# A graph kernel's third stage: ScalarE copies two blocks of x into PSUM for each group, VectorE adds from there, and two transposes share a bank

## What was changed

Before, VectorE's both_ends read four SBUF tiles: XDb and HB, then XSb and Y. Now ScalarE copies the group's part of XSb and XDb (128x256 float32 each) into one bank of PSUM, pL, at the end of the step before (lift), and VectorE's two additions read one operand from pL and the other from SBUF. To free that bank, the transposed rows of the targets (pH) are put into the bank of the messages' inputs (pCat): TensorE transposes the targets only after ScalarE has copied pCat away, and ScalarE copies them after normalizing the next group instead of before.

```diff
--- before.py
+++ after.py
@@ -262,7 +262,9 @@
         pT, pZ, pO = ((ps[:, 2 * q, :], ps[:, 2 * q + 1, :]) for q in range(3))
         pD = ps[:, 6, 0:TILES * D]
         pB = ps[:, 7, 0:D]
-        pCat, pC, pH, pR, pM, pX = (ps[:, q, :] for q in range(6))
+        pCat, pC, pL, pR, pM, pX = (ps[:, q, :] for q in range(6))
+        pH = pCat
+        pL = pL.rearrange("p (h k f) -> p h k f", h=2, f=D)
         pM2 = pR.rearrange("p (k f) -> p k f", f=P)[:, :, 0:D]
         pF = ps[:, 6:8, :].rearrange("p b (k n) -> p (b k) n", n=256)
 
@@ -304,6 +306,7 @@
         back_done, scaled, moments_read, var_in, var_ready, spread_ready, msT_done, msT_ready, final_done = (
             sem(t + "_3") for t in ("back_done", "scaled", "moments_read", "var_in", "var_ready", "spread_ready",
                                     "msT_done", "msT_ready", "final_done"))
+        lifted = sem("lifted_3")
         final_order, out_ready, ones_set = (sem(t + "_3") for t in ("final_order", "out_ready", "ones_set"))
 
         block = ctx.enter_context(nc.Block())
@@ -785,6 +788,9 @@
                 for k in range(TILES):
                     ins = T(pCat[:, k:GROUP:TILES], cat[b % 2][:, q * TILES + k, :], ident[:, :])
                 ins.then_inc(catT_done, 1)
+
+            def targets(j):
+                pe.wait_ge(catT_ready, j + 1)
                 for k in range(TILES):
                     ins = T(pH[0:D, k * P:(k + 1) * P], hd[j % 2][:, k, :], ident[:, :])
                 ins.then_inc(hdT_done, 1)
@@ -816,6 +822,7 @@
                 if i >= 6:
                     finals(i - 6)
                 if 2 <= i < G + 2:
+                    targets(i - 2)
                     messages(i - 2)
                 if 5 <= i < G + 5:
                     spread(i - 5)
@@ -936,6 +943,15 @@
                             scale=rstd3[i % 2][:, t:t + 1])
                 ins.then_inc(h_ready3, 1)
 
+            def lift(i):
+
+                b, q = divmod(i, BATCH)
+                part = slice(q * TILES, (q + 1) * TILES)
+                act.wait_ge(xb_loaded[b % XB_N], 48 * (b // XB_N + 1))
+                need(act, summed, i)
+                A(pL[:, 0, :, :], XSb[b % XB_N][:, part, 0:D], ACT.Copy)
+                A(pL[:, 1, :, :], XDb[b % XB_N][:, part, :], ACT.Copy).then_inc(lifted, 1)
+
             def squares_in(j):
 
                 act.wait_ge(msg_done, j + 1)
@@ -968,6 +986,7 @@
                 need(act, final_done, j - 1)
                 A(msT[j % 2][:, :], pM[:, :], ACT.Copy).then_inc(msT_ready, 1)
 
+            lift(0)
             for i in range(G + 6):
                 if 3 <= i < G + 3:
                     squares_in(i - 3)
@@ -979,10 +998,14 @@
                     inputs(i - 2)
                 if 1 <= i <= G:
                     normal3(i - 1)
+                if 2 <= i < G + 2:
+                    targets(i - 2)
                 if i < G:
                     root3(i)
                 if 4 <= i < G + 4:
                     spread_root(i - 4)
+                if i + 1 < G:
+                    lift(i + 1)
 
 
         @block.vector
@@ -1260,10 +1283,10 @@
             def both_ends(i):
                 b, q = divmod(i, BATCH)
                 part = slice(q * TILES, (q + 1) * TILES)
-                dve.wait_ge(xb_loaded[b % XB_N], 48 * (b // XB_N + 1))
-                V.tensor_tensor(x2[i % X2_N][:, TILES:, :], XDb[b % XB_N][:, part, :], HB[b % XB_N][:, part, :], ALU.add)
+                dve.wait_ge(lifted, i + 1)
+                V.tensor_tensor(x2[i % X2_N][:, TILES:, :], pL[:, 1, :, :], HB[b % XB_N][:, part, :], ALU.add)
                 dve.wait_ge(hop2_gathered[i % Y_N], 16 * all_sources(i % Y_N) + 64 * (i // Y_N + 1))
-                V.tensor_tensor(x2[i % X2_N][:, 0:TILES, :], XSb[b % XB_N][:, part, 0:D], Y[i % Y_N][:, :, :],
+                V.tensor_tensor(x2[i % X2_N][:, 0:TILES, :], pL[:, 0, :, :], Y[i % Y_N][:, :, :],
                                 ALU.add).then_inc(summed, 1)
 
             def halves3(i):
```

## The computation

```python
h = relu(layernorm(x));  x = x + L0(h)     # two graph convolutions
h = relu(layernorm(x));  x = x + L1(h)     # mean, min, max, std of messages by dst, 3 scalers
# L0: y = segment_sum((v @ W1)[src], dst) + b1; relu; the same again with W2, b2
# L1: m = concat(x[dst], x[src], edge_attr @ W_e + b_e) @ W_pre + b_pre
#     agg = segment mean, min, max, std of m;  out = concat(x, agg, agg*s1, agg*s2) @ W_post @ W_lin
```

## The kernel as it stood

| what | value |
|---|---|
| time, median of 3 runs | 2487.47 us (2487.0 to 2487.97) |
| the profiled execution: its time, its span | 2487.02 us, 2484.7 us |
| busy over the span: PE, DVE, ACT, POOL | 78%, 68%, 52%, 76% |
| third stage, first gather of Y issued | 1480.67 us |
| last scatter of the program issued | 2482.01 us |
| busy from 2100 to 2200 us: PE, DVE, ACT, POOL | 84.4, 70.6, 68.3, 76.2 us |
| mean granted TensorE clock from 2100 to 2200 us | 0.93 |
| ScalarE ACTIVATE over 128x256 float32, mean | 411 ns |
| gap between two GpSimd indirect DMAs, "issue" | 0.30 us |

### Profiler output for the unedited kernel

How to read it: one execution, slowest core, us unless ns; L and a number is a source line. 1 busy time by engine, 2 the same in 40 slices (tenths; PEclk the granted TensorE clock), 3 DMA queues, 4 the chain that set the end, 5 groups by cost and what they waited for, 6 DMA issues and landing times. The chain is left out here.

```text
span 2484.7 us, 36490 instructions
## 1 busy us (share of the span) xinstructions
PE 1945.9 (78%) x8910; PEld 1515.0 (61%) x8910; DVE 1677.6 (68%) x7419; ACT 1286.8 (52%) x3671; POOL 1884.5 (76%) x1970
## 2 busy tenths in 40 slices
PE   3899100999999974999898937998787878787875
PEld 1222100777777763777777725887676767676765
DVE  4999411777777753666666618998686867677773
ACT  0000231777777752444444418887576767676752
POOL 7777777777777777777777777777777777777777
PEclk9999555555555555555555558999898989898988
DMA  6421895455554552474444334344342424333210
GB/s 133 134 55 52 305 407 181 120 150 153 143 150 142 142 152 69 124 218 116 116 117 121 106 96 112 119 125 116 85 124 78 124 80 121 84 117 84 78 36 20
DMA packets 236520, 310.77 MB, mean 125 GB/s; under 512 B 120880, under 2 KB 164055, under 8 KB 236310
## 3 DMA queue, kind: packets, MB, share of 16 engines
q1 hardware_dynamic: 134302, 194.49, 24.0%
q0 software_dynamic: 62720, 61.82, 12.1%
q10 hardware_dynamic: 39288, 52.13, 6.3%
HBM read 194.26 MB, written 116.75 MB: 125 GB/s over the span
## 5 line engine op out<-in xcount | busy, mean ns | idle before, releaser
L560 POOL DMA_INDIRECT out_dram<-xdrow,sidx_i x392 | 386.3, 986 | 119.4 <-issue 117.9
L556 POOL DMA_INDIRECT Y<-hop,slots_i x392 | 377.4, 963 | 119.5 <-issue 118.8
L556 POOL DMA_INDIRECT XS<-hop,slots_i x392 | 370.0, 944 | 119.5 <-issue 115.5
L556 POOL DMA_INDIRECT XS<-xaug_d,src_i x392 | 369.9, 944 | 119.5 <-issue 116.4
L556 POOL DMA_INDIRECT xdrow<-in_x_dram,dst_i x360 | 347.9, 966 | 109.7 <-issue 109.7
L655 PEld LDWEIGHTS ps<-w,S 65*128 65x128 f32 x1568 | 385.5, 330 | 0.2
L655 PE MATMUL ps<-w,S 65*128 65x64 f32 x1568 | 382.1, 422 | 0.0
L1225 DVE TENSOR_TENSOR_SCAN S<-kp,S,ps 64x512 f32<-64x512 bf16 x194 | 244.9, 1263 | 182.3 <-PE ps L740 182.3
L895 ACT ACTIVATE h<-XD,shift,rstd 128x64 f32<-128x64 f32 x784 | 278.6, 428 | 0.0
L655 PE MATMUL ps<-f_xn,r 128*128 128x192 f32 x784 | 251.9, 403 | 4.1 <-DVE t L1325 3.3
L655 PE MATMUL ps<-w_pair,dT 128*128 128x128 f32 x784 | 239.5, 461 | 0.0
(11 more groups left out here) (229 smaller groups left out, 3955.0 us busy)
## 6 DMA issues: line engine op xcount, KB each, us to landing
xaug_d<-xa ACTq DMA_DIRECT2D x48, 520.0 KB, 11.5
XD<-in_x_dram SPq DMA_DIRECT2D x48, 512.0 KB, 5.0
hop<-zb SPq DMA_DIRECT2D x48, 512.0 KB
out_dram<-XD SPq DMA_DIRECT2D x48, 512.0 KB, 5.4
masks<-masks_d SPq DMA_DIRECT2D x24, 1024.0 KB
xl<-in_x_dram ACTq DMA_DIRECT2D x36, 512.0 KB, 9.6
xsrc_d<-XS SPq DMA_DIRECT2D x24, 520.0 KB, 5.3
XSb<-xsrc_d SPq DMA_DIRECT2D x24, 520.0 KB, 4.0
```

The source lines that it names most:

```text
L556: pool.indirect_dma_start(dest, None, table, bass.IndirectOffsetOnAxis(ap=index.bitcast(U32), axis=0)).then_inc(done, 16)
L560: pool.indirect_dma_start(table, bass.IndirectOffsetOnAxis(ap=index.bitcast(U32), axis=0), source, None, bounds_check=N - 1, oob_is_err=Fa ...
```

## Forecast, written ahead of the run

GpSimd was taken to bound the third stage. Of 15.3 us DMA excess, 3 for turns and perhaps 2 for rounding left about 10; final keeps perhaps 2, so about 8 goes: 2479.5 us, range 2476 to 2485.5.

## On the chip

New time over old: 0.9968, so close to no change.

The changed kernel takes 2478.81 us against 2486.4 us for the kernel before on the same chip: 7.6 us less, a ratio of 0.9968 with a 95% interval of 0.9958 to 0.9978. The profiled execution's span goes from 2484.7 to 2476.9 us.

A forecast was written before the change was run, and what follows sets the result against it.

The forecast's parts named there:

- What bounds the stage: Third stage: GpSimd's own issue of 784 indirect DMAs bounds it; work moved between VectorE, ScalarE and TensorE earns nothing by itself.
- About 10 us of contention: Third stage: of 15.3 us DMA excess over undisturbed durations, about 10 us comes from VectorE additions with two SBUF operands.
- 3 us for the turns between gathers and scatters: First DMAs after each turn run long without any VectorE addition near: estimated 0.13 us in each of 24 rounds.
- 2 us left by final's own addition: final's addition of t0 and t2 keeps two SBUF operands and still causes perhaps 2 us of contention.
- 8 us removed: Third stage: giving both additions of both_ends a PSUM operand removes about 8 us of GpSimd's DMA time.
- ScalarE's two copies hide: ScalarE gets two copies of about 0.41 us a group in the third stage, which add no time.
- The growth of VectorE's step: VectorE's step of about 7.8 us may grow to 8.3 to 8.9, below GpSimd's 10.2 us a group.
- The reordered transposes: TensorE's later transposes of the targets hide in VectorE's wait for gathered rows; no separate size was given.
- The way to end slower: Longer hand-overs between ScalarE, TensorE and VectorE make a step 10.5 us, about 2515 us total; slower given 0.04.
- The rival reading: Reordering shifts the steps so fewer DMAs meet an addition, giving part or all of 7.6 us; no chance given.

## Afterwards

### Why the prediction was right

The main cause is this: an addition of VectorE with both operands in SBUF holds up an indirect DMA that GpSimd begins meanwhile, and GpSimd's indirect DMAs follow each other without a gap but their issue through the whole third stage. Giving the additions one operand in PSUM takes the hold-up away: with only the SBUF operands put back into the changed kernel, all its other parts kept, it took 2486.8 us, against 2486.7 for the kernel before and 2478.8 for the changed one.

- What bounds the stage: GpSimd, and not VectorE, ScalarE or TensorE. Right. In both kernels nearly all of the 119.4 and 119.5 us of idle time ahead of its gathers and scatters is its own issue. Tripling the additions in the changed kernel added work to VectorE on every step and the kernel took 2476.4 us, not more.
- About 10 us of contention in the kernel before. Right. Over the undisturbed 0.944 us a gather and 0.972 a scatter, its 784 DMAs had an excess of 12.6 us. Outside the first two DMAs of each run of gathers or scatters it was 7.29 us, all of it in DMAs that began inside additions of two SBUF operands. The first two of each run had 5.35 us, of which 2.67 remain where no DMA is held up (in the changed kernel with tripled additions). That makes 7.29 + 2.68 = 9.97 us.
- 3 us for the turns between gathers and scatters, which no change of VectorE removes: 2.7 us, 0.12 us in each of 22 rounds where 0.13 in each of 24 was estimated.
- 2 us left by final's own addition of two SBUF tiles (t0 and t2): 1.6 us, and 0.4 more in the first two DMAs of the runs. In the kernel before, DMAs begun inside it had 1.2 us of excess in all, and in the changed kernel 2.1, so about 1 us of the 9.2 us that the two changed additions had cost came back there, as other DMAs now met it.
- 8 us removed: the gathers and scatters together lost 8.1 us (377.4 to 371.8 and 386.3 to 383.8), and the time 7.6.
- ScalarE's two copies hide: right, and they took 0.37 us each and not 0.41. The growth of VectorE's step was put too high: about 7.8 us was to become 8.3 to 8.9, and it went from 7.85 to 7.99 us on average, its wait for gathered rows taken off. Both lie below GpSimd's 10.2, so this miss did not touch the time.
- The reordered transposes cost nothing and bring nothing: alone on the kernel before, with no copies into PSUM, they gave 2486.7 us against 2486.69.
- The way to end slower, hand-overs between the engines that lengthen a step past 10.2 us, did not come near: VectorE still waited 125 of 600 us for gathered rows.

The rival reading was that the new pace of the steps lets fewer DMAs meet an addition. It fell: 75 DMAs began inside an addition of both_ends after the change, 82 before, but 1 was more than 30 ns above the undisturbed duration, against 69. And the kernel with the new pace and the SBUF operands put back had no gain.

The Trainium skill, SBUF — State Buffer, section "Who interferes with whom", says that a VectorE instruction with two SBUF inputs contends with a GpSimd instruction that reads SBUF, and that one with at most one SBUF input, outside its two-port modes, does not. This case agrees with both: 69 of 82 DMAs long with two SBUF operands, 1 of 75 with one of them in PSUM. What the DMA reads is not in the trace; its index tile, sidx_i or slots_i, lies in SBUF.

### What to carry to other kernels

Where GpSimd's indirect DMAs bound a stage, look at the spread of their durations and at what VectorE runs when the long ones begin: an elementwise operation of two SBUF tiles can be what lengthens them, though VectorE itself has time to spare. If ScalarE is not the bound, it can bring one operand into PSUM; here 0.73 us of ScalarE a group, off the path, bought 0.08 us a group on it, and only the operand's place mattered. Expect no more than the excess over the undisturbed duration, summed over all DMAs, less what other such operations will still cause.

### What the runs showed of the hardware

- The hold-up obeys a simple rule. Outside the first two DMAs of each run of gathers or scatters, 325 DMAs were more than 30 ns above the undisturbed duration and began inside an addition of two SBUF operands, over five of the kernels (the changed kernel with tripled additions has none). Their excess was the time left of the addition at the DMA's start, less 0.127 us (0.117 to 0.131 for all 325, where two additions overlap counted to the end of the second). In the changed kernel with the SBUF operands put back, one gather began 0.17 us into an addition of 0.43 us, with 0.26 us left, and took 1.08 us: 0.944 + 0.26 - 0.127. No DMA with less than 0.15 us of the addition left was lengthened by over 30 ns, 88 cases in the six kernels. It looks as if the DMA needed something that the addition holds about 0.127 us after its start, and only then. What it does at that moment no trace shows.
- At the other end of the addition there is an exception: 27 DMAs that began within its first 0.05 us were not lengthened. The addition was, and ended 0.454 to 0.458 us after the DMA's start, up to 0.50 us after its own, against 0.42 us as a rule.
- An addition with two SBUF operands that begins 0.1 us or more into the DMA mostly does no harm to either: in the changed kernel one began 0.15 us after a gather, which kept its 0.94 us, and took 0.43 us itself. The Trainium skill, SBUF — State Buffer, section "SBUF: two separate sides", calls the shared ports an exclusive lock: of a GpSimd operation that reads SBUF and a VectorE one with two SBUF inputs, whichever starts first has them for the whole instruction, and the other fully blocks. For these DMAs the trace shows a shorter hold: the addition did not wait for the 0.94 us to end, and no DMA outside the turns grew by more than about 0.3 us.
- The first two DMAs after each turn from gathers to scatters or back are a little long with no addition near: 0.99 and 0.97 us and not 0.94 for gathers. Scatters show 1.01 and 0.99 us and not 0.97. That is 2.7 us over the stage, and no run here looked into it.
